# GpSimd takes over three normalised rows, and its squares are placed anew among the slab loads

### What does this kernel compute?

```python
x = x + 0.5 * _L0_ffn_ref(_layernorm(x), qweight, scales, scaled_zeros, ffn_bias)
x = x + _L0_attn_ref(_layernorm(x), mask, weight, attn_bias)
x = x + 0.5 * _L0_ffn_ref(_layernorm(x), qweight, scales, scaled_zeros, ffn_bias)
# _L0_ffn_ref:  w = qweight * scales + scaled_zeros (a group of 128 inputs each); x @ w.T + bias
# _L0_attn_ref: w = weight, its 32x32 blocks zeroed where the mask's block has no entry; x @ w.T + bias
```

### What does the change do?

GpSimd makes the fourth quarter row (k = 3) of token tiles 5, 6 and 7, under a semaphore of its own. VectorE makes the third one (k = 2) of tiles 5 and 7 too, which ScalarE made. The sums and squares of the pass before are spread over all fourteen steps from the third slab on (they stood two to a step), and in the first short pass of a layer's end the twelve squares stand 5, 2, 2 and 3 ahead of its four loads (they stood 10, 2, 0 and 0).

```diff
     def applied0(eng, t, k):
         if k < 2:
-            eng.wait_ge(aApp, 2 * t + t // 2 + k + 1)
+            eng.wait_ge(aApp, 2 * t + min(t // 2, 2) + k + 1)
+        elif t >= 5 and k == 3:
+            eng.wait_ge(gApp, t - 4)
+        elif t >= 5:
+            eng.wait_ge(vApp, t + 4)
         elif k == 2 and t % 2:
...
 # ScalarE
             copy_out(t, 0)
-            if t % 2:
+            if t in (1, 3):
                 apply(t, 2)
...
 # GpSimd
+        def apply(t):
+            g.wait_ge(vNmi, t + 1)
+            row_free(g, t, 3)
+            g.tensor_scalar(rows[(4 * t + 3) % 3][:], res(t, 3072, 1024), mv[:, 2 * t:2 * t + 1],
+                            ist0[:, t:t + 1], ALU.subtract, ALU.mult).then_inc(gApp, 1)
...
         for q in range(NRES):
             prep(q)
+        for t in (5, 6, 7):
+            apply(t)
...
-                turns = (late[:10], late[10:], [], []) if n == 8 else (late, [], [], [])
+                turns = (late[:5], late[5:7], late[7:9], late[9:]) if n == 8 else (late, [], [], [])
...
                 if back and k >= 2:
-                    for e, u, c in back[2 * (k - 2):2 * (k - 1)]:
+                    for e, u, c in back[len(back) * (k - 2) // 14:len(back) * (k - 1) // 14]:
...
 # VectorE
-                if c == 2 and t % 2:
+                if c == 2 and t in (1, 3, 5, 6, 7):
                     apply(t - 1, 2)
-                if c == 4 and t:
+                if c == 4 and 1 <= t < 6:
                     apply(t - 1, 3)
             aggregate(t)
         scales(7)
-        apply(7, 3)
+        apply(7, 2)
```

More of the change, by code:

```diff
@@ L274, in build_nc @@
     vSt, vAgg, vNmi = sem("vSt"), sem("vAgg"), sem("vNmi")
-    aApp, vApp, tTr, aXT = sem("aApp"), sem("vApp"), sem("tTr"), sem("aXT")
+    aApp, vApp, gApp, tTr, aXT = sem("aApp"), sem("vApp"), sem("gApp"), sem("tTr"), sem("aXT")
     vMul, vPrep, gMul, gPrep = sem("vMul"), sem("vPrep"), sem("gMul"), sem("gPrep")
```

### What did one profiled run look like?

One profiled execution on the slowest core, in us unless ns is written; L12 is line 12 of the kernel. 1 busy time (PEld: TensorE's weight loads), 2 busy tenths in 40 slices (PEclk: granted clock), 3 DMA queues, 4 the chain that ended last, 5 costly groups with the idle time before them and its releaser, 6 DMA issues.

```text
span 1429.5 us, 20916 instructions; the slowest of 8 cores (1424.5 to 1429.5 us)
## 1 busy us (share of the span) xinstructions
PE 1367.4 (96%) x6704; PEld 638.7 (45%) x6704; DVE 978.4 (68%) x1246; ACT 211.7 (15%) x393; POOL 549.2 (38%) x755
## 2 busy tenths in 40 slices
PE   2799999999999988999999999999999999999998
PEld 2764444444444433444444444444444444444443
DVE  6847788888777688575676666558857466466556
ACT  4841111212212310111011011111000000000000
POOL 5414375575575611156456456450021111111220
PEclk9999999999999999999999999999999999999999
DMA  9848766576444336436436445552344244343343
GB/s 286 278 137 254 214 187 188 157 207 184 125 127 127 87 61 89 69 58 96 75 59 97 74 63 73 74 85 55 111 133 140 81 140 133 82 148 125 100 114 118
DMA packets 93131, 179.04 MB, mean 125 GB/s; under 512 B 10592, under 2 KB 24032, under 8 KB 93024
## 3 DMA queue, kind: packets, MB, share of 16 engines
q0 software_dynamic: 59184, 101.48, 33.2%
q1 hardware_dynamic: 33840, 76.23, 16.9%
HBM read 163.64 MB, written 21.10 MB: 129 GB/s over the span
## 4 chain that ended last, share of the span: by engine, by line
PE 81%; DVE 6%; issue 5%; POOL 3%; DMA 3%; ACT 2%; DVEq 0%; POOLq 0%; SPq 0%; ACTq 0%
PE ps L659 79%; POOL acc L583 3%; DVE ps L805 2%; DMA ring<-wl 1%; PE psT L634 1%; PE ps L650 1%; ACT sq L457 1%; ACT rows L418 1%; DVE stats L866 1%; DMA R<-x_in 1%; DVE R L811 1%; DVE xm L838 1%; DMA ring<-ql 0%; DVE nmi L875 0%; DVE ring L779 0%
## 5 line engine op out<-in xcount | busy, mean ns | idle before, releaser
L659 PE MATMUL ps<-xm,ring 128*128 128x512 bf16 x6036 | 1309.9, 379 | 18.8 <-DVE ring L779 6.2
L659 PEld LDWEIGHTS ps<-xm,ring 128*128 128x128 bf16 x6036 | 588.9, 98 | 740.7 <-issue 39.9
L549 POOL DMA_DIRECT2D ring<-ql x253 | 136.9, 544 | 537.9 <-PE ps L659 474.4
L787 DVE TENSOR_TENSOR ring<-ring,U 128x1024 bf16<-128x1024 bf16 (+1 forms) x247 | 207.2, 839 | 195.4 <-DMA ring<-ql 195.3
L779 DVE TENSOR_TENSOR ring<-ring,U 128x1024 bf16<-128x1024 bf16 (+1 forms) x136 | 163.6, 1209 | 143.5 <-DMA ring<-wl 143.3
L790 DVE TENSOR_TENSOR ring<-ring,U 128x1024 bf16<-128x1024 bf16 (+1 forms) x247 | 192.1, 778 | 26.4 <-DVE ring L787 0.9
L583 POOL TENSOR_TENSOR acc<-acc,sq 128x256 f32<-128x256 f32 x218 | 174.9, 802 | 51.6 <-ACT sq L457 47.8
L457 ACT ACTIVATE sq<-R 128x256 f32<-128x256 f32 x218 | 90.8, 417 | 583.5 <-POOL acc L583 575.0
L549 POOL DMA_DIRECT2D ring<-wl x136 | 74.9, 552 | 217.9 <-PE ps L659 204.4
L811 DVE SCALAR_TENSOR_TENSOR R<-ps,bias,R 128x512 f32<-128x512 f32 x128 | 96.1, 751 | 13.3
L574 POOL TENSOR_TENSOR acc<-acc,R 128x512 f32<-128x512 f32 x78 | 102.0, 1307 | 0.8
(11 more groups left out here) (48 smaller groups left out, 248.1 us busy)
## 6 DMA issues: line engine op xcount, KB each, us to landing
ring<-ql POOLq DMA_DIRECT2D x192, 256.0 KB, 2.8
ring<-wl POOLq DMA_DIRECT2D x104, 256.0 KB, 3.9
R<-x_in SPq DMA_DIRECT2D x32, 512.0 KB, 20.7
R<-x_t SPq DMA_DIRECT2D x32, 512.0 KB, 4.5
mb<-mask SPq DMA_DIRECT2D x64, 256.0 KB, 3.6
y<-R SPq DMA_DIRECT2D x64, 256.0 KB, 2.1
ring<-ql POOLq DMA_DIRECT2D x61, 192.0 KB, 2.6
ring<-wl POOLq DMA_DIRECT2D x32, 192.0 KB, 3.4
```

Source lines behind the costliest of these rows:

```text
L549: g.dma_start(out=slabs[slot(q)][:, 0:n], in_=src[16 * PS[i].p + j, :, 0:n]).then_inc(sW[slot(q)], 16)
L659: return t_.matmul(bank(u.bank), weights(i, q, kk, u), xm[:, TOK * kt + 512 * u.h:TOK * kt + 512 * (u.h + 1)], start=start, stop=stop)
L787: v.tensor_tensor(w3, w3, bass.AP(U[u], 0, [[1024, 128], [0, kts], [1, c]]), ALU.mult).then_inc(vMul, 1)
```

### What were the times without the change?

| | before |
|---|---|
| time, median of 3 runs (lowest to highest) | 1433.04 us (1430.23 to 1652.76) |
| profiled execution: its time / span of its slowest core | 1431.48 us / 1429.5 us |
| TensorE matmuls busy | 1367.4 us (96%) |
| VectorE, ScalarE, GpSimd busy | 978.4, 211.7, 549.2 us |
| ScalarE / GpSimd busy in 60 to 80 us | 18.98 / 0.00 of 20 us |
| TensorE busy in 60 to 80, 480 to 500, 500 to 520, 520 to 560 us | 15.28 of 20, 18.93 of 20, 15.74 of 20, 36.23 of 40 us |
| one GpSimd sum of 128x512 f32 (L574) / square of 128x256 f32 (L583), mean | 1307 / 802 ns |

### Faster or slower?

The edit cost 4.2% of the run time.

The changed kernel took 1490.97 us (median of 6 runs, 1489.48 to 1491.34), the kernel before 1430.76 us beside it: a ratio of 1.0418 (95% interval 1.0408 to 1.0429), clearly slower. Some executions, of the kernel before too, were slower with the cores of one die at a lower granted clock (one of 1630.6 us had 0.85 to 0.86 on one die and 0.99 or more on the other); every ratio and interval here is of the other executions alone, a median is of all.

The account below looks back on a forecast made before the run. The prediction took TensorE to bound the kernel nearly everywhere (matmuls 1367.4 of 1429.5 us). It summed 2 us in the start and 2 us at each change of layer, from 1433.0 to 1427 us, range 1422 to 1433 us.

Parts of the forecast that it names:

- the spread of the sums and squares over the steps of a pass: In the passes: squares spread over fourteen steps let the ring's loads leave a little earlier, giving nothing where TensorE is full.
- The strongest way to a slower time: GpSimd's rows late or slowing VectorE's statistics, later squares holding loads back 1 to 2 us at pass ends: about 1437 us.
- GpSimd's rows: Start, tiles 5 to 7: ScalarE sets the pace and loses rows; GpSimd's take perhaps 2.6 us each; say 2 us saved.
- The changes of layer: At both changes of layer, fewer squares ahead of a slab load let it leave earlier, some 2 us saved at each.
- the first change: First change of layer: load about 5 us less delayed, but its buffer released near 494 us, so about 2 us saved.
- the second change: Second change of layer: same row of squares, from 949.60 us to a transfer at 959.23 us; again some 2 us saved.
- The sum: 2 us in the start and 2 us at each change of layer, from 1433.0 us to 1427 us.

### Why was the prediction wrong?

- **The main cause, which the prediction missed.** The prediction put the spread of the sums and squares over the steps of a pass at nothing. It said that the squares spread over fourteen steps would let loads leave earlier and "give nothing where TensorE is full". In fact the spread is the whole loss. GpSimd, ScalarE, VectorE and TensorE are tied in a ring by program order: GpSimd's last four squares of a pass stand behind a load that waits for the end of TensorE's pass; ScalarE can't square until GpSimd has emptied the square buffer (one square waited 9.07 us); the halvings of the finished pass stand behind those squares; and TensorE can't go on until VectorE has taken the halved results out of PSUM. At the end of six passes of the first layer TensorE stood still, 41.6 us in all (0.3 us before), and its matmuls took 15.4 us more, as the granted clock fell to 0.50 in the gaps: 56.7 of the 58.7 us that the span grew. With the spread alone in the old kernel the ratio of the times was 1.0434; with the spread alone undone it was 1.0002 (the wait 0.3 us), and with the spread kept and only ScalarE's halvings put ahead of those squares 1.0011 (the wait 0.3 us). The second layer has the spread too but no halving on ScalarE, and shows no such wait.
- **The strongest way to a slower time** was named as GpSimd's rows slowing VectorE, and later squares holding loads back, 1 to 2 us at the ends of passes, 1437 us. The ends of passes and late squares were right. The link was wrong (squares held back the halvings, not the loads), and so the size: a wait of 5 to 7 us at a pass's end, and some 2.5 us more by the clock.
- **GpSimd's rows: 2 us were to be saved in the start.** Two steps failed. The prediction said that ScalarE sets the pace there. In the odd tile 5 it doesn't: without its third row of 1.25 us on ScalarE the tile took the same 8.35 us, as TensorE's transposes and small matmuls fill most of it (61.51 to 67.49 us). And I took 2.6 us for a GpSimd row, doubling its sum of half that size; it took 3.78 us. That is longer than the slack that the even tile and the last one leave it: TensorE waited 2.4 us for two of the three. From the first row of tile 5 to the first full-width matmul (512 columns) it took 26.1 us instead of 25.4 us (60.13 to 86.23 us; before, 61.97 to 87.35 us). The Trainium skill, "GPSIMD Engine Reference", section 3.1, gives about 2.6 cycles per element for a sum of two inputs, and "Trainium Kernel Development and Optimization" of the Trainium skill, in its section on the NeuronCore's architecture, a clock of 1.2 GHz; an estimate from these pages is 2.2 us for such a sum of 1024 columns. The trace's 3.78 us is of another operation, a subtraction and a product with f32 in and bf16 out, and is longer; the measurement decides.
- **The changes of layer: 2 us each were to be saved.** The prediction let the load of the delayed slab leave earlier, as fewer squares stood ahead of it. With the spread undone, the waits that it counted fell from 5.3 to 2.9 us at the first change, as forecast. But 1.2 us of it went to the next wait, for a masked slab (2.7 to 3.9 us). At the second change the wait was only 1.6 us and became 2.1 us. That the squares delayed a load there did not mean that TensorE waited that long for it. I had also put the release of the buffer at about 494 us; the load left at 491.4 us without a wait, 4.8 us earlier than before, and it still gave no more: VectorE, without a gap from 483.86 to 504.80 us, had become what TensorE waited for.
- **The sum** of those terms as measured: 0.7 us lost in the start, 2.4 us gained and 1.2 us given back at the first change, 0.5 us lost at the second, so nothing, which is what the kernel with the spread undone shows (a ratio of 1.0002). That part was small, as said, but its 2 us each did not come; and the forecast of 1427 us fell by the spread.

### What carries over to other kernels?

Before work is moved along an engine's program, look at what stands in front of the new place and how long that waits, and at who needs what stands behind it. Here four short squares stood behind a load that waits for the end of a stage, where one had stood, and through one shared buffer and a second engine's program order that wait reached the busiest engine, at the ends of six passes. An engine that is busy 14% of the span, as ScalarE is here, can still hold the critical path when its instructions stand in the wrong order; the first thing to read is which instruction it stands at, not how busy it is.

### What did the runs show of the hardware that was not expected?

- Gaps at the ends of six passes of 6.9 us on average (41.6 us in all) and of 4.8 us (28.8 us in all, with the spread over thirteen steps) cost TensorE about the same in clock: 1382.8 and 1384.7 us of matmuls, against 1367.4 us in the kernel before. Behind a gap, where the granted clock was 0.50, eight matmuls took 396 to 446 ns each instead of 216 ns.
- ScalarE did not run its halvings past a square that waited: with their results ready, they began at 230.72 us, behind three squares, where TensorE had ended its pass at 225.38 us. "TensorE: Matmul & The Clock Gate" of the Trainium skill, in its section on the array's architectural detail, says that the queues of ScalarE and VectorE are strictly first in, first out; the trace agrees, with the square's 9.07 us of waiting.
- A GpSimd row of 128 by 1024 took 3.78 us in all three tiles, where the same row took VectorE a median of 0.81 us and ScalarE 1.24 us.
